# An involution block and a linear-attention block on one core: the loop over images is cut at another place, and the chains between the stages are reordered

## The chip, the cores and the metric

The kernel runs on one core of a Trainium2 chip. The metric is the device time of that core in microseconds for one execution; lower is better. Five engines work side by side, each on its own list of instructions, and wait for each other through semaphores: TensorE (PE, matmuls, with its weight loads listed as PEld), VectorE (DVE), ScalarE (ACT), GpSimd (POOL) and SyncE (SP), which issues most DMAs.

## The reference

Eight images of 256 channels and 128 x 128 pixels pass through two residual blocks, both on a group norm over 32 groups:

```python
# layer 0: involution; 9 weights for each pixel and group of 16 channels
xn = gn(x)
y  = w1 @ xn + b1; y = depthwise3x3(y) + bd; w = w2 @ y + b2
x  = x + sum over kh,kw of shift(xn, kh, kw) * w[group, kh, kw]
# layer 1: linear attention with 8 heads of 32 channels
xn = gn(x)
q, k = softplus(Wq @ xn + bq), softplus(Wk @ xn + bk);  v = Wv @ xn + bv
kv   = k @ v.T                       # per head, over all 16384 pixels
norm = 1 / (q . (sum(k) + eps))
x  = x + (q @ kv) * norm
```

All is in float32; the key projection is done in three float16 products that together keep float32's accuracy.

## The kernel before, in words

One image (16 MB) lies whole in SBUF, as `X`, 128 channels by 2 halves by 16384 pixels. The stages of one image are:

1. The involution, 32 blocks `s` of 4 rows. For each block ACT normalises (L407), PE makes the weights (L903 `y_of`, L924 `depthwise`, L938 and L941 `weights`) and turned copies of the pixels (L912 `fill`), DVE multiplies (L689), POOL adds (L351, L358, L363), PE turns the sums back and gathers them (L949), and DVE adds two rows at a time to X (L712 `add_rows`). ACT then reads every finished block of X twice for the sums of the second group norm (`sum_x1`, L455 the deviations from the old group mean, L458 their squares).
2. **Turn A**, from involution to attention: the second group norm. DVE adds up the sums (L736 to L743), PE averages over the groups (L882), DVE takes the deviation of each channel's mean and squares it, PE averages that (L885), DVE makes the variance (L580), ACT takes a logarithm and an exponential of it (L399, L401), and DVE refines the root (L586 to L595). What waits for it is `split_x` (L754 to L759), which makes the input of the key products (L1017, L1020).
3. The key pass, 64 pairs of rows. PE makes k and transposed pixels, ACT and DVE the softplus, PE adds k times x into two banks (`kx_add`, L1038).
4. **Turn C**, from the key pass to the output pass, the fold: DVE copies the banks out (L792), PE turns them (L1072, L1076), DVE copies again (L800, L801), PE multiplies with Wv (L1084, L1086), DVE masks the result (L804). `q_of` (L1065) makes the first block's query products, `q_relu` on DVE (L815) frees their banks.
5. The output pass, 32 blocks `t`: PE makes the queries of t+1 (L1065), the numerators and denominators of t (L1100) and turns block t-1 (`turn`, L1111); ACT makes the logarithm part of the softplus, POOL adds the two parts (L382), DVE does `q_relu`, `divide` (L822 and twice L827) and `add_output` (L837), SP stores the block and loads the next image's block into its place. DVE takes the statistics of each loaded block (L556). The last three blocks of the next image are loaded into `tail`, since their places in X are still in use, and are copied into X at the end (`place_tail`, L320).
6. **Turn B**, from the output pass to the next image's involution: the first group norm of the next image, with `groupnorm_start` (L566) and `groupnorm_end`.

Every engine runs `images`: a hardware loop (`Fori`, L242) over images 0 to 6 whose body is one whole image, from involution to output pass, and then image 7 written out behind it. So each engine jumps back from turn B to the start of an involution, six times. Inside a stage there are short loops of two blocks each. The order in each engine's list is the order of the code; nothing is scheduled by a planner. Waits are semaphore counts, such as `gn_in` (three steps for each norm), `gn_mm`, `gn_root` and `gn_ready`; `x_placed` tells DVE that the last three blocks are in X, and `ring_clear` tells ACT that a row of the ring is zero.

## Time and profile before

| | |
|---|---|
| median of 3 runs | 6878.6 us (6878.16 to 6878.9) |
| profiled execution: own time | 6879.9 us |
| profiled execution: span of the core | 6877.9 us |
| PE busy | 6503.7 us, 95% of the span |
| DVE busy | 5831.4 us, 85% |
| ACT busy | 4331.2 us, 63% |
| POOL busy | 3456.0 us, 50% |
| granted TensorE clock, mean | 0.98 of full |
| DMA | 286 MB, mean 42 GB/s |

Busy time says which engine works most of the span; it doesn't say what the few microseconds between two stages cost, which are read from the timeline. In a timeline each row is one instruction, or several alike that are merged, with the idle time of its engine before it in brackets and the engine and line that ended the idle time. The times are microseconds from the start of the span. A granted clock of 1.00 is 2.4 GHz, of 0.50 1.2 GHz; a figure between is a mean over a stretch that had both.

### The profile page before, as it was taken

To read this page: it belongs to the slowest core of one execution; us is meant where nothing else is said; L and a number is where in the kernel's file an instruction comes from. 1 tells how busy PE (TensorE), PEld (TensorE's weight loads), DVE (VectorE), ACT (ScalarE), POOL (GpSimd) and SP (SyncE) were. 2 spreads that over 40 slices of the span, in tenths; PEclk is the share of its full clock that TensorE was granted. 3 is DMA by queue.
4 is the path that set the end of the run, shared out by engine and by line. 5 is a ranking of instruction groups with operands and counts; after the bars stand their busy time and mean duration, and the time that the engine had idled before them with its cause. 6 is when DMAs were issued, how large, how long until landed. Compare 5 with 4: busy or idle time off the path is not lost.

```text
span 6877.9 us, 146968 instructions
## 1 busy us (share of the span) xinstructions
PE 6503.7 (95%) x43812; PEld 5332.2 (78%) x43812; DVE 5831.4 (85%) x8720; ACT 4331.2 (63%) x8225; POOL 3456.0 (50%) x3076
## 2 busy tenths in 40 slices
PE   4989999899999999999999999999999999999999
PEld 4878678786787867878678786787867877678776
DVE  7988889888898888988889888898788987889876
ACT  3766557666576666766667666675666756667565
POOL 4960369603695036940379404793047930489203
PEclk9999999999999999999999999999999999999999
DMA  3000320004200042000410005100051000500002
GB/s 103 0 4 0 122 83 0 4 0 131 74 0 4 0 140 65 0 4 0 152 54 0 4 0 160 45 0 4 9 162 34 0 4 12 169 24 0 3 9 89
DMA packets 149123, 286.46 MB, mean 42 GB/s; under 512 B 9445, under 2 KB 10474, under 8 KB 148970
## 3 DMA queue, kind: packets, MB, share of 16 engines
q1 hardware_dynamic: 143258, 273.57, 12.5%
q10 hardware_dynamic: 5712, 11.01, 0.5%
q8 instruction: 77, 1.26, 0.1%
q14 instruction: 76, 0.62, 0.0%
HBM read 139.32 MB, written 134.22 MB: 40 GB/s over the span
## 4 chain that ended last, share of the span: by engine, by line
PE 69%; POOL 13%; issue 11%; DVE 3%; DMA 1%; POOLq 1%; ACT 1%; DVEq 1%; SPq 0%; ACTq 0%
PE ps L1065 13%; PE ps L1038 13%; PE ps L1020 10%; POOL place L358 9%; PE ps L949 7%; PE ps L1100 6%; PE ps L924 4%; POOL arena L351 3%; PE ps L1028 3%; PE ps L1111 3%; PE ps L1017 2%; PE ps L941 2%; PE ps L903 2%; PE ps L912 2%; DVE arena L689 1%
## 5 line engine op out<-in xcount | busy, mean ns | idle before, releaser
L689 DVE TENSOR_TENSOR arena<-ps,arena 128x512 f32<-128x512 f32 (+2 forms) x2176 | 2368.8, 1153 | 1.4 <-issue 1.4
L382 POOL TENSOR_TENSOR arena<-arena 128x512 f32<-128x512 f32 x512 | 651.2, 1273 | 3033.3 <-DVE arena L815 2732.4
L358 POOL TENSOR_TENSOR place<-arena 128x768 f32<-128x768 f32 x1024 | 1870.8, 1827 | 39.4 <-DVE arena L689 29.9
L1038 PE MATMUL ps<-arena 128*128 128x257 f32 x4096 | 978.3, 381 | 13.4 <-DVE arena L769 13.1
L1065 PE MATMUL ps<-X,place 128*128 (+1 forms) x2048 | 936.8, 600 | 10.0 <-DVE arena L815 10.0
L949 PE MATMUL ps<-turns,place 128*128 128x128 f32 x6144 | 862.7, 277 | 78.4 <-POOL place L363 40.6
L1020 PE MATMUL ps<-wk_parts,arena 128*128 128x256 f16 x6144 | 826.0, 275 | 0.0
L1038 PEld LDWEIGHTS ps<-arena 128*128 128x128 f32 x4096 | 736.3, 190 | 100.7 <-DVE arena L769 16.7
L949 PEld LDWEIGHTS ps<-turns,place 128*128 128x128 f32 x6144 | 692.0, 141 | 147.0 <-POOL place L358 96.2
L351 POOL TENSOR_TENSOR arena<-w_last,arena 128x256 f32<-128x256 f32 x1024 | 638.7, 624 | 281.2 <-DVE w_last L681 281.2
L466 ACT ACTIVATE arena<-ps,k_unscale 128x512 f32<-128x512 f32 x512 | 352.2, 688 | 679.1 <-PE ps L1020 643.3
L949 PE MATMUL ps<-turns,arena 128*128 128x128 f32 x5120 | 729.1, 273 | 2.8 <-DVE arena L689 2.7
L924 PE MATMUL ps<-y,wdiag 128*128 128x256 f32 x3072 | 709.7, 380 | 3.7 <-ACT y L418 3.7
L466 ACT ACTIVATE arena<-ps,q_bias 128x512 f32<-128x512 f32 x512 | 347.9, 680 | 560.8 <-PE ps L1065 556.4
L470 ACT ACTIVATE arena<-arena 128x512 f32<-128x512 f32 x1024 | 647.0, 632 | 76.2
L472 ACT ACTIVATE arena<-arena 128x512 f32<-128x512 f32 x1024 | 646.7, 632 | 69.5
L1065 PEld LDWEIGHTS ps<-X,place 128*128 128x128 f32 x2048 | 373.8, 193 | 384.2 <-issue 372.2
L1020 PEld LDWEIGHTS ps<-wk_parts,arena 128*128 128x128 f16 x6144 | 606.2, 99 | 77.1
L949 PEld LDWEIGHTS ps<-turns,arena 128*128 128x128 f32 x5120 | 600.9, 142 | 30.6 <-issue 4.7
L924 PEld LDWEIGHTS ps<-y,wdiag 128*128 128x128 f32 x3072 | 563.3, 190 | 77.7 <-ACT y L418 7.5
L1100 PEld LDWEIGHTS ps<-arena 128*128 128x128 f32 x4096 | 499.8, 190 | 130.1 <-issue 118.6
L767 DVE TENSOR_SCALAR arena<-ps,k_unscale 128x512 f32<-128x512 f32 x512 | 384.5, 751 | 219.9 <-ACT arena L472 219.8
(123 smaller groups left out, 10223.1 us busy)
## 6 DMA issues: line engine op xcount, KB each, us to landing
out_dram<-X SPq DMA_DIRECT2D x256, 512.0 KB, 3.3
X<-x_in SPq DMA_DIRECT2D x235, 512.0 KB, 4.2
arena<-x_in ACTq DMA_DIRECT2D x21, 512.0 KB, 4.9
X<-arena SPq DMA_DIRECT2D x21, 512.0 KB, 4.2
place<-wqv_in SPq DMA_DIRECT2D x8, 512.0 KB, 3.6
arena<-wk_in SPq DMA_DIRECT2D x1, 256.0 KB
turns<-turns_in SPq DMA_DIRECT2D x1, 192.0 KB
w_s<-w2t_in SPq DMA_DIRECT2D x1, 144.0 KB
```

The source lines that it names most:

```text
L351: nc.gpsimd.tensor_tensor(prod[:, r, TAPS - 1, :].rearrange("p (g c) -> p g c", c=GC), w_last[:, r // 2, r % 2, :].unsqueeze(2).to_broadca ...
L358: ins = nc.gpsimd.tensor_tensor(sums[:, r % 2, :, :], prod[:, r, 0:KW, :], prod[:, r, KW:2 * KW, :], ALU.add)
L382: nc.gpsimd.tensor_tensor(q_sb[:, par, h, :], q_sb[:, par, h, :], q_act[:, par, h, :], ALU.add).then_inc(q_ready, 1)
L466: ins = nc.scalar.activation(dst, z, ACT.Abs, scale=scale, bias=bias)
L470: nc.scalar.activation(dst, dst, ACT.Exp, scale=-1.0)
L689: return nc.vector.tensor_tensor(prod[:, r, lo:lo + n, :].rearrange("p (r k) (g c) -> p r k g c", r=rows, c=GC), ps[:, W_BANK + r // 2, w: ...
L924: ins = mm(ps[:, Y2_BANK, 0:2 * COLS].rearrange("p (r c) -> p r c", r=2), wdiag[:, e, kw, :], y[:, par, e:e + 2, kw:kw + COLS], start=(e = ...
L949: return mm(ps[:, INV_BANK + r // 2, o:o + P], source, turns[:, k % KW, :], start=start, stop=stop, is_transpose=True)
L1020: ins = mm(z, x_parts[:, par, xp, h, t * P:(t + 1) * P], wk_parts[:, wp, h, :], start=False, stop=(h == 1 and xp == 1))
L1038: ins = mm(ps[:, KX_BANK + h, 0:XO], k_sb[:, par, t, h * P:(h + 1) * P], xt_sb[:, par, t, :], start=(first(u, 1) and t == 0), stop=(isinst ...
L1065: ins = mm(z, wqv[:, ih, h * P:(h + 1) * P], X[:, ih, bass.ds(t * BP, BP)], start=(ih == 0), stop=(ih == 1))
L1100: ins = mm(ps[:, NUM_BANK + c, h * NUM_COLS:(h + 1) * NUM_COLS], q_sb[:, par, h, c * P:(c + 1) * P], kv_w[:, h, :], start=True, stop=True)
```

## The change

The list of each engine but SP is cut at another place. Involution and attention are functions of their own; `both_blocks` does the involution of image 0, then loops over i = 0 to 6 with the attention of image i and the involution of image i+1, and then does the attention of image 7. The jump back lies between the last block of an involution and turn A. The last `add_rows` of an image belongs to the attention.

Turn A: for the last block (512 pixels) ACT takes only the squares; the plain sum is taken by DVE from X, in one reduction over 2 x 512 elements per partition. The group norm takes one product on PE in place of two: the sums of deviations and squares are averaged over the group, and the variance is the mean square minus the square of the mean deviation. The refinement of the root has three steps behind the first product in place of four, for both norms, and the negated mean is computed before ACT's result is waited for.

Turn C: PE makes `q_of(0, 0, 0)` before the last `kx_add` and `q_of(0, 0, 1)` right behind it; DVE does the first `q_relu` before it masks the fold's result; PE's wait for the mask stands before the first numerators and no longer before the second block's query products.

Turn B: block 31's reciprocals and quotients lie inside the waits of the group norm, its turn on PE lies behind the norm's two products, `add_output(30)` and `add_output(31)` come behind the norm, and SP asks for block 28 of the next image before it stores block 29. In image 7 `add_output(30)` comes before `divide(31)`. The bank of the norm's products is 0 in place of 2.

```diff
-        GN_BANK, SHIFT_BANK = 2, 6
+        GN_BANK, SHIFT_BANK = 0, 6
...
+        def both_blocks(eng, involution, attention):
+
+            involution(0)
+            with eng.Fori(0, IMAGES - 1) as i:
+                attention(i, False)
+                involution(i + 1)
+            attention(IMAGES - 1, True)
...
                 next_load(LOADS[1] - 1, 1)
+                next_load(LOADS[0] - 1, 0)
                 store(NB - TAIL, 1)
-                next_load(LOADS[0] - 1, 0)
...
-                    nc.scalar.activation(unread[:, :], xa, ACT.Identity, bias=gn_neg[:, h:h + 1],
-                                         accum_out=x1_sums[:, 0, h, bass.ds(b, 1)])
-                    act.drain()
+                    if not (isinstance(b, int) and b == NB - 1):
+                        nc.scalar.activation(unread[:, :], xa, ACT.Identity, bias=gn_neg[:, h:h + 1],
+                                             accum_out=x1_sums[:, 0, h, bass.ds(b, 1)])
+                        act.drain()
...
-            def groupnorm_end(n, meanwhile=None):
-
+            def groupnorm_end(n, first_wait=None, second_wait=None):
+
+                if first_wait is not None:
+                    first_wait()
...
                 nc.vector.tensor_tensor(gn_dev[:, :], gn_dev[:, :], gn_dev[:, :], ALU.mult).then_inc(gn_in, 1)
+                if second_wait is not None:
+                    second_wait()
                 dve.wait_ge(gn_mm, 2 * n + 2)
                 nc.vector.scalar_tensor_tensor(gn_var[:, :], ps[:, GN_BANK, 4:6], GN_EPS, gn_avg[:, :],
                                                ALU.add, ALU.add).then_inc(gn_in, 1)
-                if meanwhile is not None:
-                    meanwhile()
+                groupnorm_root(n)
+
+            def groupnorm_x1(n):
+
+                nc.vector.tensor_reduce(x1_tot[:, :, :], x1_sums[:, :, :, :], mybir.AxisListType.X, ALU.add).then_inc(gn_in, 2)
+                dve.wait_ge(gn_mm, 2 * n + 2)
+                far, square = ps[:, GN_BANK, 0:2], ps[:, GN_BANK, 2:4]
+                nc.vector.tensor_scalar(gn_dev[:, :], far, 1.0 / PIX, None, ALU.mult)
+                nc.vector.tensor_scalar(gn_avg[:, :], square, 1.0 / PIX, GN_EPS, ALU.mult, ALU.add)
+                dve.drain()
+                nc.vector.tensor_tensor(gn_mean[:, :], gn_mean[:, :], gn_dev[:, :], ALU.add)
+                nc.vector.tensor_tensor(gn_dev[:, :], gn_dev[:, :], gn_dev[:, :], ALU.mult)
+                dve.drain()
+                nc.vector.tensor_tensor(gn_var[:, :], gn_avg[:, :], gn_dev[:, :], ALU.subtract).then_inc(gn_in, 1)
+                groupnorm_root(n)
+
+            def groupnorm_root(n):
+
+                nc.vector.tensor_scalar(gn_neg[:, :], gn_mean[:, :], -1.0, None, ALU.mult)
                 dve.wait_ge(gn_root, n + 1)
-
                 nc.vector.tensor_tensor(gn_t[:, :], gn_r0[:, :], gn_r0[:, :], ALU.mult)
                 dve.drain()
-                nc.vector.tensor_tensor(gn_t[:, :], gn_t[:, :], gn_var[:, :], ALU.mult)
-                dve.drain()
-                nc.vector.tensor_scalar(gn_t[:, :], gn_t[:, :], -0.5, 1.5, ALU.mult, ALU.add)
-                dve.drain()
-                nc.vector.tensor_tensor(gn_rstd[:, :], gn_r0[:, :], gn_t[:, :], ALU.mult)
-                dve.drain()
-                nc.vector.tensor_scalar(gn_neg[:, :], gn_mean[:, :], -1.0, None, ALU.mult)
-                nc.vector.scalar_tensor_tensor(gn_shift[:, :], gn_mean[:, :], -1.0, gn_rstd[:, :],
-                                               ALU.mult, ALU.mult).then_inc(gn_ready, 1)
+                nc.vector.scalar_tensor_tensor(gn_t[:, :], gn_t[:, :], -0.5, gn_var[:, :], ALU.mult, ALU.mult)
+                dve.drain()
+                nc.vector.scalar_tensor_tensor(gn_rstd[:, :], gn_t[:, :], 1.5, gn_r0[:, :], ALU.add, ALU.mult)
+                dve.drain()
+                nc.vector.tensor_tensor(gn_shift[:, :], gn_neg[:, :], gn_rstd[:, :], ALU.mult).then_inc(gn_ready, 1)
...
-                add_rows(NB - 1, 1)
+
+            def attention(i, last):
+                add_rows(i, NB - 1, 1)
+                dve.drain()
+                ends = x1_sums[:, 0, :, NB - 1]
+                nc.vector.tensor_reduce(ends, X[:, :, PIX - BP:PIX], mybir.AxisListType.X, ALU.add)
+                dve.drain()
+                nc.vector.scalar_tensor_tensor(ends, gn_mean[:, :], -float(BP), ends, ALU.mult, ALU.add)
+                dve.drain()
                 dve.wait_ge(x1_summed, NB * (i + 1))
-                nc.vector.tensor_reduce(x1_tot[:, :, :], x1_sums[:, :, :, :], mybir.AxisListType.X, ALU.add)
-                dve.drain()
-                nc.vector.tensor_scalar(x1_tot[:, :, :], x1_tot[:, :, :], 1.0 / PIX, None, ALU.mult)
-                dve.drain()
-                nc.vector.tensor_tensor(x1_sq[:, :], x1_tot[:, 0, :], x1_tot[:, 0, :], ALU.mult)
-                nc.vector.tensor_tensor(mean_var[:, :, 0], x1_tot[:, 0, :], gn_mean[:, :], ALU.add)
-                dve.drain()
-                nc.vector.tensor_tensor(mean_var[:, :, 1], x1_tot[:, 1, :], x1_sq[:, :], ALU.subtract).then_inc(gn_in, 1)
-                groupnorm_end(2 * i + 1)
+                groupnorm_x1(2 * i + 1)
...
                 nc.vector.tensor_copy(kxt_sb[:, :, :].rearrange("p h m -> p (h m)"), ps[:, FOLD_BANK + 1, :]).then_inc(fold_in, 1)
+                q_relu(0, 0)
                 dve.wait_ge(fold_mm, 2 * i + 2)
...
-                for t in (NB - 2, NB - 1):
-                    if t == NB - 2:
-                        q_relu(NB - 1, 1)
-                    divide(t, t % 2)
-                    add_output(t - 1)
-                    if not last:
-                        for b in ((NB - 6, NB - 5) if t == NB - 2 else (NB - 4,)):
-                            stat_loaded(i + 1, b, b // 2, b % 2)
+                q_relu(NB - 1, 1)
+                divide(NB - 2, 0)
+                add_output(NB - 3)
                 if not last:
+                    for b in (NB - 6, NB - 5, NB - 4):
+                        stat_loaded(i + 1, b, b // 2, b % 2)
                     groupnorm_start()
-                if last:
-                    add_output(NB - 1)
+
+                    def first_wait():
+                        reciprocals(NB - 1)
+                        dve.drain()
+
+                    def second_wait():
+                        dve.wait_ge(out_mm, NB * (i + 1) - 2)
+                        quotient(NB - 1, 1, 0)
+                        quotient(NB - 1, 1, 1).then_inc(ratio_ready, 1)
+
+                    groupnorm_end(2 * i + 2, first_wait, second_wait)
+                    add_output(NB - 2)
                 else:
-                    groupnorm_end(2 * i + 2, lambda: add_output(NB - 1))
-
-            images(dve, image)
+                    add_output(NB - 2)
+                    divide(NB - 1, 1)
+                add_output(NB - 1)
+
+            both_blocks(dve, involution, attention)
...
+            def groupnorm_x1(n):
+
+                pe.wait_ge(gn_in, 3 * n + 2)
+                mm(ps[:, GN_BANK, 0:4], gmean[:, :], x1_tot[:, :, :].rearrange("p s h -> p (s h)"),
+                   start=True, stop=True).then_inc(gn_mm, 2)
...
-                kx_add(PAIRS - 1, 1)
                 q_of(0, 0, 0)
+                kx_add(PAIRS - 1, 1)
+                q_of(0, 0, 1)
+
...
-                q_of(0, 0, 1)
                 pe.wait_ge(fold_in, 3 * i + 2)
...
-                pe.wait_ge(fold_in, 3 * i + 3)
-
                 def numerators(t, par):
 
                     pe.wait_ge(q_ready, 2 * (NB * i + t) + 2)
-                    if not first(t, 1):
+                    if first(t, 1):
+                        pe.wait_ge(fold_in, 3 * i + 3)
+                    else:
                         pe.wait_ge(ratio_ready, NB * i + t)
                     for c in range(BR):
                         for h in range(HALVES):
...
-                turn(NB - 1, 1)
                 if not last:
                     groupnorm(2 * i + 2)
-
-            images(pe, image)
+                turn(NB - 1, 1)
+
+            both_blocks(pe, involution, attention)
```

DVE at turn B, before: from the last quotients (L827) over the norm to the jump back (L242) and the next image's first memset (L730). `stats`, `mean_var` and the names with gn_ belong to the norm, X<-ps is `add_output`.

```order
L827 TENSOR_TENSOR arena<-ps,rden 128x4x128
L837 TENSOR_TENSOR X<-ps,X 128x2x512 [waits out_mm]
...
L566 BN_AGGR mean_var<-stats 128x2 x2
...
L580 SCALAR_TENSOR_TENSOR gn_var<-ps,gn_avg 128x2 [waits gn_mm]
L837 TENSOR_TENSOR X<-ps,X 128x2x512 [waits out_mm]
...
L595 SCALAR_TENSOR_TENSOR gn_shift<-gn_mean,gn_rstd 128x2
L242 REGISTER_ALU
L242 COMPARE_AND_BRANCH
L730 MEMSET arena 128x256
```

The same place after the change; L857 are the quotients, L577 the statistics' sums, L875 both calls of `add_output`.

```order
L577 BN_AGGR mean_var<-stats 128x2 x2
L852 REGISTER_ALU
L853 RECIPROCAL rden<-ps 128x32 [waits num_mm]
...
L591 TENSOR_TENSOR gn_dev<-gn_dev 128x2
L907 REGISTER_ALU
L857 TENSOR_TENSOR arena<-ps,rden 128x4x128 [waits out_mm]
L857 TENSOR_TENSOR arena<-ps,rden 128x4x128
...
L595 SCALAR_TENSOR_TENSOR gn_var<-ps,gn_avg 128x2 [waits gn_mm]
...
L623 TENSOR_TENSOR gn_shift<-gn_neg,gn_rstd 128x2
L875 TENSOR_TENSOR X<-ps,X 128x2x512 [waits out_mm] x2
L757 MEMSET arena 128x256
```

The quotients moved from before the norm into it, both additions moved behind it, and no jump is left at this place.

PE at turn C, before: from the last `kx_add` (L1038) over the fold (L1072 to L1086) to the second block's query products (L1065 with waits).

```order
L1038 MATMUL ps<-arena 128x257 x3
L1065 MATMUL ps<-X,place 128x512 x2
L1070 ISA
L1072 MATMUL ps<-turns,arena 1x128 [waits fold_in]
...
L1076 MATMUL ps<-turns,arena 128x128 x4
L1065 MATMUL ps<-X,place 128x512 x2
...
L1086 MATMUL ps<-bv_row,arena 128x128
L1091 REGISTER_ALU
L1062 REGISTER_ALU [waits fold_in]
L1065 MATMUL ps<-X,place 128x512 [waits q_relu_ready]
```

The same after the change: L1092 is `kx_add`, L1117 are the query products, L1126 to L1139 the fold, L1152 the numerators.

```order
L1117 MATMUL ps<-X,place 128x512 x2
L1088 REGISTER_ALU
L1092 MATMUL ps<-arena 128x257 [waits kt_evac,k_ready]
L1092 MATMUL ps<-arena 128x257 x3
L1117 MATMUL ps<-X,place 128x512 x2
L1124 ISA
L1126 MATMUL ps<-turns,arena 1x128 [waits fold_in]
...
L1139 MATMUL ps<-bv_row,arena 128x128
L1114 ISA
L1117 MATMUL ps<-X,place 128x512 [waits q_relu_ready]
...
L1152 MATMUL ps<-arena 128x132 [waits fold_in]
```

Both halves of the first block's query products stand ahead of the fold, and the wait for the masked fold moved from the second block's query products to the numerators.

## Rows read from the trace of the kernel before

**Rows 1.** The page, part 4: shares of the span along the chain that ended last.

```profile
PE 69%; POOL 13%; issue 11%; DVE 3%; DMA 1%; POOLq 1%; ACT 1%; DVEq 1%; SPq 0%; ACTq 0%
```

**Rows 2.** Waits, whole run: engine line waited for: us in total, times, longest us.

```profile
PE ps L903 <- ACT xn L407: 36.7, 8, 5.0
DVE arena L730 <- issue: 22.1, 6, 3.7
```

**Rows 3.** Timeline, turn A of image 0: start us, us, engine line op out<-in xcount [idle before <-releaser].

```profile
460.81 0.69 DVE L712 TENSOR_TENSOR X<-ps,X 128x512 f32<-128x512 f32 x1 [2.68 <-PE ps L949]
...
465.04 0.29 DVE L736 TENSOR_REDUCE x_tot<-x_sums 128x4 f32<-128x128 f32 x1 [3.53 <-ACT unread L458]
...
466.17 0.59 PE L882 MATMUL ps<-mean_var,gmean 128*128 128x4 f32 x2 [5.39 <-DVE mean_var L743]
...
468.17 0.16 DVE L580 SCALAR_TENSOR_TENSOR gn_var<-ps,gn_avg 128x2 f32<-128x2 f32 x1 [0.68 <-PE ps L885]
...
468.88 0.16 DVE L586 TENSOR_TENSOR gn_t<-gn_r 128x2 f32<-128x2 f32 x1 [0.54 <-ACT gn_r L401]
...
470.17 0.74 DVE L754 TENSOR_SCALAR arena<-X,gn_rstd,gn_shift 128x256 f32<-128x256 f32 x2
...
472.23 0.39 PE L1017 MATMUL ps<-k_parts,ones_bf 96*128 96x256 bf16 x1 [4.10 <-DVE arena L759]
```

**Rows 4.** Groups of instructions by line: x count, busy us, mean ns, idle before.

```profile
L636 DVE TENSOR_REDUCE w_max<-arena 128x1 f32<-128x512 f32 x1 | 0.7, 686 | 0.0
```

**Rows 5.** Timeline, turn B from image 0 to image 1.

```profile
921.28 2.46 DVE L556 BATCH_NORM_STATS2 stats<-X 128x6 f32<-128x512 f32 x4
...
926.49 1.29 DVE L556 BATCH_NORM_STATS2 stats<-X 128x6 f32<-128x512 f32 x2
...
929.81 0.59 PE L882 MATMUL ps<-mean_var,gmean 128*128 128x4 f32 x2 [2.00 <-DVE mean_var L566]
...
931.89 1.21 DVE L837 TENSOR_TENSOR X<-ps,X 128x1024 f32<-128x1024 f32 x1
...
934.04 0.15 DVE L595 SCALAR_TENSOR_TENSOR gn_shift<-gn_mean,gn_rstd 128x2 f32<-128x2 f32 x1
...
935.02 2.93 ACT L407 ACTIVATE xn<-X,gn_shift,gn_rstd 128x512 f32<-128x512 f32 x4 [2.54 <-DVE gn_shift L595]
...
936.59 1.98 PE L903 MATMUL ps<-xn,w_s 128*64 128x256 f32 x8 [4.82 <-ACT xn L407]
...
946.69 0.19 DVE L681 COPY w_last<-ps 128x32 f32<-128x32 f32 x1 [8.51 <-PE ps L941]
```

**Rows 6.** The page, part 6: DMA issues, KB each, us from issue to landing.

```profile
out_dram<-X SPq DMA_DIRECT2D x256, 512.0 KB, 3.3
...
X<-arena SPq DMA_DIRECT2D x21, 512.0 KB, 4.2
```

**Rows 7.** Timeline, turn C of image 0, from key pass to output pass.

```profile
719.18 2.00 PE L1038 MATMUL ps<-arena 128*128 128x257 f32 x8 [1.64 <-DVE arena L769]
...
723.85 1.88 PE L1065 MATMUL ps<-X,place 128*128 128x512 f32 x4
...
724.39 0.67 DVE L801 COPY arena<-ps 128x512 f32<-128x512 f32 x1
...
727.68 0.49 DVE L804 TENSOR_TENSOR arena<-ps,headmask 128x128 f32<-128x128 f32 x2 [2.62 <-PE ps L1086]
...
728.88 5.40 PE L1065 MATMUL ps<-X,place 128*128 128x512 f32 x8 [1.24 <-DVE arena L815]
...
735.91 3.60 PE L1065 MATMUL ps<-X,place 128*128 128x512 f32 x8
```

**Rows 8.** Windows around turn C: busy us (x count) by engine, granted clock, DMA share.

```profile
722.00:729.00 7.00, 5.76 (x28) 3.22 (x27) 2.86 (x9) 3.90 (x6) 0.09 (x1) 1.00 0.00 1
729.00:733.00 4.00, 4.00 (x6) 1.68 (x7) 0.65 (x2) 0.80 (x2) 2.39 (x2) 0.57 0.84 256
```

**Rows 9.** Timeline, the end of image 7.

```profile
6872.36 1.06 PE L1111 MATMUL ps<-turns,arena 128*128 128x128 f32 x8 [2.16 <-DVE X L837]
```

71 lines of the change are left out of this document (38 added, 33 removed).

## The prediction

> **What bounds the kernel now.** I read the page first. The chain that ended last lies on PE for 69% of the span, with 11% of "issue", time in which nothing is waited for that the profile shows [rows 1]. PE is busy for 95% of the span, so a stage in full flow has little to give; what is left are places where PE stands. The list of waits names them: PE's first product of an involution waits for ACT 8 times, 36.7 us in all [rows 2]. Such waits come once per image, so I took the timeline of image 0 at its three turns.
>
> Turn A [rows 3]: PE has nothing from 460.78 (466.17 less the 5.39 of idle) to the first key product at 472.23, but for two tiny norm products. Here one chain sets the time: last `add_rows`, four ACT passes (461.50 to 465.04), DVE's small steps, two products, ACT's root, DVE's refinement, `split_x`. Turn B [rows 5] is the same from the last statistics at 926.49 to 936.59. Turn C [rows 7] has two holes, 1.64 us before the last `kx_add` and 1.24 us before the second block's queries. Whatever shortens a turn's chain moves all that comes later, since PE runs nearly without holes between turns and the same chains restart the stage: so these microseconds count in full, 8 times for A and C and 7 times for B.
>
> **Turn A, shortened chain.** Four ACT passes take 3.54 us, two take 1.77. Beside them DVE now sums 2 x 512 elements. A reduction over 512 took 0.686 us [rows 4], over 128 0.29 [rows 3], so 1.03 ns an element and 1.2 us for 1024; with one small step and drains 1.6 us, just under ACT's 1.77. Gain 1.77. (Were DVE the later one by its bound, a reduction at twice that price, 1.1 us of it would be lost.)
>
> From the reduction (465.04) to the variance (468.17) it took 3.13 us. The two products took 0.63 each with hand-over, the three DVE steps between them 0.74 together, so 0.25 a step. Now: reduction and hand-over 0.34, one product 0.63, two steps 0.55: 1.52, gain 1.6. The root chain, 468.88 to 470.17, loses one step, and the negated mean now lies in ACT's shadow: gain 0.3. Together 3.65 us, nothing being added behind them.
>
> **Turn A, the jump.** The jump back to the loop's start costs DVE 3.7 us of idle each of 6 times, 22.1 in all, with nothing waited for [rows 2]. It now stands before the last `add_rows`, at images 1 to 6. Cover: DVE waits 2.68 us for PE there [rows 3], and before that executes an addition of 0.69 behind which the jump can already be read. Uncovered: between 0.3 (3.7 less 3.37) and 1.0 (3.7 less 2.68); I take 0.5. PE jumps too, after its last gather at 460.78, and has the product of the norm at about 464.1 (465.04 less 1.77, plus 0.5 and 0.34). Before, its jump was hidden in 4.82 us of idle [rows 5], so it costs between nothing and 4.82; at DVE's 3.7 PE would be ready at 464.5, at 3.3 on time; I take 0.1 of loss, bounds 0 and 1.5. ACT's jump lies in its wait for the last addition. Turn A: 8 x 3.65 less 6 x 0.6 = 25.6 us.
>
> A rule speaks against all that is said of the jump. The Trainium skill (Advanced Engine Details and Errata, Control Flow Timing) gives about 108 ns for a compare-and-branch, so where it stands should not matter. The trace disagrees with 3.7 us at this long loop's end. By the rule turn A would give 3.6 us more than I say and turn B, without its jump's share below, 5 less.
>
> **Turn B.** Block 28's statistics started at 926.49, though those before ended at 923.74 [rows 5]: the 2.75 us between held block 31's reciprocals and quotients and `add_output(30)`. They move. Block 28 has to be loaded by then; its load now starts 3.3 us after its own store instead of behind the store of block 29, and lands some 3 us earlier, just in time. Statistics end at 925.03 and the first product, 2.03 later as before, at 927.06. Then 0.63 for it, 0.7 for the steps to 928.4, and the second product to 929.05; DVE's two quotients (0.65 each) run from 928.4 to 929.7 and hold the variance back by 0.65. Variance, ACT's two and DVE's four steps take 0.16, 0.55 and 0.9: `gn_shift` ends at 931.3 instead of 934.19. ACT starts at once at 931.35; before, it started at 935.02, 0.83 after `gn_shift`, still in its own jump. Its first two passes feed PE 1.57 later, 932.9.
>
> But PE has `turn(31)` in front now, and this needs bank space that `add_output(30)` frees. That is behind `gn_shift`: 931.3 + 1.2 = 932.5. The turn takes 1.06 at full clock [rows 9], up to 2.1 at half; I take 1.2. So `y_of` starts at 933.75, not 936.59: gain 2.84, six times, and 2.0 before image 7, where there was no jump. Turn B: 19.0 us. Its bounds: 1.9 less per turn if the turn runs slow and the quotients hold more, 0.85 more if nothing queues behind `turn(31)`.
>
> What is late next: `add_output(31)` ends at 935.0 (before 933.1), and its store and the copy of the last block into X take 3.3 + 4.2 us [rows 6], to 942.6. DVE's first multiplication needs it; that started at 946.7 [rows 5], now 943.9. Still 1.3 us of cover, less any contention of five transfers within 8 us.
>
> **Turn C.** `q_of(0, 0, 0)` (1.8 us, half of 3.60 [rows 7]) now fills the hole of 1.64 before the last `kx_add`, which is 0.1 to 0.2 late. The fold's second part waited until `q_of(0, 0, 1)` ended at 725.73; now it starts when DVE's copy ends, 724.39 + 0.67 = 725.06, and takes the same 1.9 us, to 727.1. DVE's first `q_relu` lies in that time, so the second block's queries start there and not at 728.88: gain 1.7.
>
> And there is the clock. Those 8 matmuls took 5.40 us, the next 8 took 3.60 [rows 7]; over 729 to 733 the granted clock was 0.57, before it 1.00 [rows 8]. PE had been idle for 1.24 us and had run small products. Its idle time from 717.5 on falls from 2.9 to 1.1 us (a new hole before 725.06). Either the dip goes (1.8 us more) or it stays. I take half, 0.9. Turn C: 8 x 2.6 = 20.8 us; ends 13.6 and 28.
>
> **The rest.** The end of image 7: `add_output(30)` now lies before the quotients, so the 2.16 us that PE waited before `turn(31)` [rows 9] become the 2.75 of rows 5 and some hand-over: a loss of 0.7. The first norm of image 0 gains 0.3. SyncE's own loop, the short loops and the steady blocks stay as they are; bank 0 for the norm collides with nothing, its last reader (`q_relu`) is done.
>
> Sum: 25.6 + 19.0 + 20.8 + 0.3 - 0.7 = 65.0 us. The profiled execution took 6879.9, 1.3 more than the median of the runs: 6814.9, or 6813.6 against the median. I say **6814**.
>
> **Rivals.**
> - The gains are eaten in part. Turn C's dips stay (7.2 less), both jumps at turn A show in full (another 0.5 + 1.4 for 6 turns: 11 less), the copy of block 31 comes 1 us late at 7 turns (7 less): about 6839. For it: the covers are thin. Against: each has its own cover, and they are independent.
> - More than forecast. All dips go (7.2 more), the jump is read fully in the shadow of the additions (3.6 more): about 6803. For it: the hole just before the dip is gone.
> - Slower: the granted clock. PE restarts after each turn at half clock, and the 4 us at 0.57 cost 1.8 us [rows 8, 7]. If the changed idle pattern kept the clock low for longer, each further microsecond at half costs about 0.45. Decisive from 65 / 15 = 4.3 us per turn, so from 10 us more of half clock at each of the 15 turns A and B; with 13 us more it is 6814 + 15 x 13 x 0.45 = about 6902. Against it: PE's idle time gets shorter everywhere.
> - The change does nothing: the first blocks of each stage were paced by something that doesn't move (DVE's ring, the loads). Then 6875 or so. Against it: both stages restart from the very chain that is cut.
>
> **Chances.** Forecast 0.62 (its own range 6806 to 6826), eaten in part 0.20, more 0.13, slower 0.03, nothing 0.02. The range 6798 to 6838 takes in the first three nearly whole. A measurement of this kernel can tell 0.2%, 14 us, from no change: faster 0.95, same 0.02, slower 0.03.
>
> **What would show it.** In turn A one norm product instead of two; DVE's reduction near 1.2 us and ended before ACT's passes; 7.1 us from the last `add_rows`' end to the first key product at images 0 and 7 (10.7 before); in images 1 to 6 an idle of 3.1 to 3.7 us on DVE before that `add_rows`. In turn B ACT starting within 0.1 us of `gn_shift`'s end, and 12.5 us from the start of the last blocks' statistics (921.28) to `y_of`, 15.3 before. In turn C the second block's queries within 0.1 us of the fold's last product, and 3.6 us long where the clock held. I am wrong if the stretches between the turns grow by more than a microsecond, or if PE waits in a turn for something not named here.

## The result: 41.5 us less, and where they are

The changed kernel takes 6837.25 us (median of 4 runs, 6830.88 to 6837.4) against 6878.75 of the kernel before on the same chip: ratio 0.9937, 95% interval 0.992 to 0.9954. The forecast was 6814, its range 6798 to 6838. The direction and most of the mechanisms are right; a third of the gain is missing. The profiled execution is the fastest of the four (6830.9, span 6829.0) and is compared with the one profiled before (6879.9, span 6877.9): 49.0 us less, 48.9 by the spans.

I cut both traces at the same instructions of PE and summed each stage. "Turn A" is from the start of the last gather product to the first key product, "turn B" from the start of the last numerator product to the next `y_of`, "turn C" from the start of the last `kx_add` product to the first numerators.

| us in all | before | after | difference | forecast |
|---|---|---|---|---|
| start to first `y_of` | 87.1 | 84.1 | -3.0 | -0.3 |
| 8 involutions | 2991.25 | 2984.44 | -6.8 | 0 |
| 8 turns A | 94.3 | 85.9 | -8.4 | -25.6 |
| 8 key passes | 1984.7 | 1987.1 | +2.4 | 0 |
| 8 turns C | 106.5 | 89.6 | -16.9 | -20.8 |
| 8 output passes | 1505.8 | 1505.8 | 0 | 0 |
| 7 turns B | 99.4 | 82.0 | -17.4 | -19.0 |
| end behind the last numerators | 8.8 | 10.0 | +1.2 | +0.7 |

Turn A is the one that failed. By image it was 11.7 to 11.9 at all 8; now it is 8.4, 11.6, 11.5, 11.6, 11.6, 11.7, 11.5 and 8.1. Images 0 and 7, at which no engine jumps, have the whole gain; images 1 to 6 have 0.2 us of it.

The changed kernel's turn A at image 0, which answers to [rows 3] (timeline: start us, us, engine line op, tiles, shape, and in brackets the idle before and what ended it):

```profile
460.38 0.69 DVE L700 TENSOR_TENSOR X<-ps,X 128x512 f32<-128x512 f32 x1 [3.61 <-PE ps L1001]
...
461.17 1.22 DVE L766 TENSOR_REDUCE x_sums<-X 128x2 f32<-128x1024 f32 x1
...
462.91 0.29 DVE L601 TENSOR_REDUCE x_tot<-x_sums 128x4 f32<-128x128 f32 x1 [0.28 <-ACT unread L467]
...
463.34 0.56 PE L936 MATMUL ps<-x_tot,gmean 128*128 128x4 f32 x2 [3.00 <-DVE x_tot L601]
...
464.55 0.16 DVE L610 TENSOR_TENSOR gn_var<-gn_avg,gn_dev 128x2 f32<-128x2 f32 x1
...
465.25 0.16 DVE L617 TENSOR_TENSOR gn_t<-gn_r 128x2 f32<-128x2 f32 x1 [0.46 <-ACT gn_r L409]
...
466.22 0.73 DVE L781 TENSOR_SCALAR arena<-X,gn_rstd,gn_shift 128x256 f32<-128x256 f32 x2
...
468.28 0.40 PE L1071 MATMUL ps<-k_parts,ones_bf 96*128 96x256 bf16 x1 [4.38 <-DVE arena L786]
```

The same turn at image 1, on PE and DVE:

```profile
1297.48 1.49 PE L1001 MATMUL ps<-turns,place 128*128 128x128 f32 x6
1305.22 0.59 PE L936 MATMUL ps<-x_tot,gmean 128*128 128x4 f32 x2 [6.25 <-issue]
```

```profile
1299.00 0.69 DVE L700 TENSOR_TENSOR X<-ps,X 128x512 f32<-128x512 f32 x1 [3.56 <-PE ps L1001]
...
1301.53 0.28 DVE L601 TENSOR_REDUCE x_tot<-x_sums 128x4 f32<-128x128 f32 x1 [0.28 <-ACT unread L467]
1305.84 0.16 DVE L604 TENSOR_SCALAR gn_dev<-ps 128x2 f32<-128x2 f32 x1 [4.03 <-PE ps L936]
```

DVE's sums start at 1301.53, as planned: 2.53 us behind the start of the last `add_rows`, as at image 0. They are ready at 1301.8. PE's product comes at 1305.22. Nothing that the profile shows held it ("issue"), and the list of waits has this six times, 37.4 us in all:

```profile
PE ps L936 <- issue: 37.4, 6, 6.3
...
PE ps L936 <- DVE x_tot L601: 6.0, 2, 3.0
```

Part 3 of the page shows what PE did instead (queue, kind: packets, MB, share). The kernel before, then the changed one:

```profile
q8 instruction: 77, 1.26, 0.1%
```

```profile
q8 instruction: 83, 1.36, 0.1%
```

Six fetches of code more, of 16 KB each (1.36 MB by 83), for six jumps. In the trace PE's branch record lasts from 1297.3 to 1301.0, with one fetch of this queue at 1298.31; its wait for the sums is met at 1301.9, and a second fetch begins at 1302.91. The first product is issued 2.3 us later, and a third fetch begins at 1306.48. It is alike at all six jumps. My theory from here: the jump's target lies so close to the end of its block of code that the next block must be fetched before the product, in full view.

Turn C, after, at image 0 and at image 2, on PE ([rows 7] before):

```profile
720.26 0.71 PE L1137 MATMUL ps<-place,arena 128*128 128x128 f32 x4 [1.10 <-DVE arena L838]
...
722.37 3.70 PE L1117 MATMUL ps<-X,place 128*128 128x512 f32 x8
```

```profile
2405.19 0.71 PE L1137 MATMUL ps<-place,arena 128*128 128x128 f32 x4 [1.10 <-DVE arena L838]
...
2407.76 6.53 PE L1117 MATMUL ps<-X,place 128*128 128x512 f32 x8
```

The same work in the same order, 3.70 us or 6.53. The granted clock was 1.00 around the first and 0.54 around the second (windows: stretch, length, busy by engine, clock, DMA share, GB/s):

```profile
723.00:729.00 6.00, 6.00 (x28) 3.61 (x27) 2.17 (x4) 3.78 (x6) 1.70 (x2) 1.00 0.75 248
...
2408.00:2414.00 6.00, 6.00 (x8) 2.47 (x9) 1.10 (x3) 1.95 (x3) 0.54 (x2) 0.54 0.69 225
```

Five images have turn C at 9.96 us, three at 13.26; before it was 13.3 at all. So either 3.36 us or 0.06: nothing in between.

Turn B, after, from image 0 to 1 ([rows 5] before):

```profile
913.15 3.65 DVE L567 BATCH_NORM_STATS2 stats<-X 128x6 f32<-128x512 f32 x6
...
922.71 0.16 DVE L623 TENSOR_TENSOR gn_shift<-gn_neg,gn_rstd 128x2 f32<-128x2 f32 x1
922.79 1.22 DVE L875 TENSOR_TENSOR X<-ps,X 128x1024 f32<-128x1024 f32 x1
922.91 2.93 ACT L415 ACTIVATE xn<-X,gn_shift,gn_rstd 128x512 f32<-128x512 f32 x4 [0.94 <-DVE gn_shift L623]
924.15 1.94 PE L1163 MATMUL ps<-turns,arena 128*128 128x128 f32 x8 [3.35 <-DVE X L875]
...
926.02 1.98 PE L955 MATMUL ps<-xn,w_s 128*64 128x256 f32 x8
...
935.66 0.19 DVE L716 COPY w_last<-ps 128x32 f32<-128x32 f32 x1 [8.03 <-PE ps L993]
```

ACT starts 0.04 us after `gn_shift`, where it was 0.83. `turn(31)` ran at half clock, 1.94 us where I had taken 1.2. From the statistics' start to `y_of` it is 12.87 us; 12.5 were forecast, 15.3 before.

### The profile page after: what moved, and what is told of

Its sections match the earlier page's. It is cut to its first block, busy times and chain, and to the rows that moved or that the text cites. A ratio compares the mean times of both kernels' runs of the same rounds, so it can differ in the third digit from the quotient of the medians.

```text
span 6829.0 us, 146865 instructions
## 1 busy us (share of the span) xinstructions
PE 6497.2 (95%) x43796; PEld 5331.3 (78%) x43796; DVE 5835.1 (85%) x8688; ACT 4310.1 (63%) x8193; POOL 3451.9 (51%) x3076
## 3 DMA queue, kind: packets, MB, share of 16 engines
q1 hardware_dynamic: 143258, 273.57, 12.5%
q8 instruction: 83, 1.36, 0.1%
## 4 chain that ended last, share of the span: by engine, by line
PE 72%; POOL 11%; issue 10%; DVE 3%; DVEq 1%; DMA 1%; POOLq 1%; ACT 0%; SPq 0%; ACTq 0%
PE ps L1117 13%; PE ps L1092 13%; PE ps L1074 10%; POOL place L365 8%; PE ps L1001 8%; PE ps L1152 7%; PE ps L976 5%; PE ps L1082 3%; PE ps L1163 3%; POOL arena L358 3%; PE ps L993 3%; PE ps L955 2%; PE ps L1071 2%; PE ps L964 2%; DVE arena L724 2%
## 5 line engine op out<-in xcount | busy, mean ns | idle before, releaser
L1092 PE MATMUL ps<-arena 128*128 128x257 f32 x4096 | 977.5, 381 | 0.6 <-DVE arena L796 0.5
L1117 PE MATMUL ps<-X,place 128*128 (+1 forms) x2048 | 932.0, 597 | 0.0
L1092 PEld LDWEIGHTS ps<-arena 128*128 128x128 f32 x4096 | 736.2, 190 | 90.9 <-DVE arena L796 7.2
L1117 PEld LDWEIGHTS ps<-X,place 128*128 128x128 f32 x2048 | 373.0, 192 | 370.6 <-issue 369.1
L1152 PEld LDWEIGHTS ps<-arena 128*128 128x128 f32 x4096 | 499.8, 190 | 130.4 <-issue 119.0
```

What stands on the lines that cost most here:

```text
L1092: ins = mm(ps[:, KX_BANK + h, 0:XO], k_sb[:, par, t, h * P:(h + 1) * P], xt_sb[:, par, t, :], start=(first(u, 1) and t == 0), stop=(isinst ...
L1117: ins = mm(z, wqv[:, ih, h * P:(h + 1) * P], X[:, ih, bass.ds(t * BP, BP)], start=(ih == 0), stop=(ih == 1))
L1152: ins = mm(ps[:, NUM_BANK + c, h * NUM_COLS:(h + 1) * NUM_COLS], q_sb[:, par, h, c * P:(c + 1) * P], kv_w[:, h, :], start=True, stop=True)
```

## The experiments

Times are medians in us, ratios against the kernel before on the same chip (its medians there: 6878.1 to 6880.5). Stages are cut as in the table.

**e1_pad.** Does the place of the jump's target in the code matter?

```
             pe.wait_ge(w_max_in, 1)
+            for _ in range(3):
+                mm(ps[0:1, GN_BANK, 0:P], w_max[:, :], ident, start=True, stop=True)
```

> The changed kernel with three extra products on PE in its first lines, ahead of the first norm (12 more instructions of code, under 2 us of time, once). Everything that PE executes in the loop is the same, but its code, the loop's first instruction too, lies 12 instructions further on. Theory A: at images 1 to 6 of the changed kernel PE loses 3.2 us in turn A (11.6 us from last gather to first key product instead of 8.4) because the jump lands just before the end of a block of instructions, so that a second block is fetched in full view (the row: PE ps L936 after 6.3 us of issue, and two fetches of 16 KB, at 1298.3 and 1302.9). With 12 instructions more the target lies early in a block: turn A falls to about 8.4 at images 1 to 6, the time by 6 x 3.2 = 19 us, to about 6818. Rival B: the 6.3 us are the price of PE's jump back as such, or of the short wait and the two-cycle restart behind it: turn A stays at 11.6 and the time at 6837.

6819.94, ratio 0.991 (0.9895 to 0.9925). Turn A is 8.09 to 8.20 at all 8 images, 65.2 us in all. Fetches of q8: 77 again. PE now waits for the sums, eight times 3.0, and no "issue":

```profile
PE ps L936 <- DVE x_tot L601: 23.9, 8, 3.0
```

Theory A holds. The jump's own 3.3 to 3.8 us are hidden here, at no cost to the turn. Behind each jump q8 has two fetches here and three in the changed kernel. The second begins 4.9 to 5.5 us after the branch record's start here and 5.2 to 5.6 there, so at about the same time; but here the norm's product has gone out by then, at 4.3 to 4.4 us, and there it comes 2.2 to 2.5 us behind that fetch. Turn C had the drop at five images here, in the changed kernel's profile at three: 6.6 us that the time has beside it.

**e8_pad256.** The control: more padding, of just one block.

```
+            for _ in range(64):
+                mm(ps[0:1, GN_BANK, 0:4], w_max[:, :], ident[:, 0:4], start=True, stop=True)
```

> The changed kernel with 64 small products (256 instructions of code) at PE's start, where the run before had 3 (12 instructions) and won turn A back. 256 instructions of 64 bytes are just one fetch of 16 KB, so the loop's first instruction lies at the same place within its block as in the changed kernel. Theory A (place within the block decides): turn A is again 11.5 to 11.7 us at images 1 to 6 and 8.2 at images 0 and 7, PE's first product of the norm has about 6.3 us of issue; time 6837 or up to 15 us more for the start. Rival (any displacement or the few us at the start shift a phase that decides): turn A stays at 8.1 to 8.2, time about 6820 to 6830.

6831.41, ratio 0.9929 (0.9913 to 0.9946). Turn A at images 1 to 6 is 11.2 to 11.9 again, 8.20 at images 0 and 7, and the wait is back:

```profile
PE ps L936 <- issue: 37.5, 6, 6.7
```

Fetches: 84, the 83 and one for the longer start. So it is the place within the block, not displacement as such. One packet more for 256 more instructions of PE also says that q8 carries PE's code. Turn C had a half value once, 11.60, with a drop half as long.

**e12_chain.** The shortened chains alone, on the kernel before (ACT's two passes, DVE's sum of the last rows, one product of the norm, the shorter root).

```
-                groupnorm(2 * i + 1)
+                groupnorm_x1(2 * i + 1)
```

> The kernel before with only the shortened normalisation chains: two of ACT's four last passes gone, DVE's sum of the last rows beside them, one product of the norm instead of two, one step less at the root. The loop stays before the involution, the order in turns B and C stays. The forecast's term: 3.65 us at each of 8 images, turn A from 11.8 to 8.15, and 0.2 to 0.3 at turn B's root, which ACT's jump hides at images 1 to 6. So -29 us, -1 for the first norm and what is left: 6849 to 6851. If turn A falls by the same at all 8 images, the loss at 6 of them in the changed kernel belongs to the jump alone. Rival: PE's clock, low over turn A, falls longer since the same products lie closer, and gives 0.5 us or more back in the key pass (it grows from 248.2).

6852.52, ratio 0.9961 (0.9947 to 0.9974): 28.0 us less. Turn A is 8.14 to 8.35 at all 8 images, 66.2 in all, the key passes 1984.0 in all against 1984.7, so they give nothing back. The forecast's 29.2 for this term measured 28.2.

**e3_cutonly.** The cut of the loop alone, on the kernel before.

```
-            images(pe, image)
+            both_blocks(pe, involution, attention)
```

> The kernel before with only the cut of the loop moved to between involution and key pass. Theory A: turn A grows where the jump now stands, at images 1 to 6, by 2.5 us if PE needs 6.3 us there as in the changed kernel (its first norm product came 4.6 us after the last gather before), by 0.5 if its code falls in a better place; turn B loses the 0.83 us that ACT's jump and the rest of DVE's stood open, 6 times. Total +10 us at most (6889), or -2 (6877). The forecast priced turn A at +0.6 and turn B at -0.8 to -1.0 each: 6876 to 6878. Told apart by turn A at images 1 to 6 against images 0 and 7.

6879.92, ratio 0.9999 (0.999 to 1.0008): nothing. Turn A is 12.4 to 13.0 at images 1 to 6 and 11.7 to 11.9 at the two others (+5.4 us in all), turn B 13.5 to 13.7 where it was 14.2 to 14.5 (-4.2). q8 has 83 fetches here too. There are three fetches behind each jump, as in the changed kernel. I read it so that in the old long chain most of the second fetch lay beside ACT's four passes; the forecast's net (6876 to 6878) is not told apart from this by the total.

**e2_oldcut.** The other way round: the changed kernel without the cut.

```
-            involution(0)
             with eng.Fori(0, IMAGES - 1) as i:
+                involution(i)
                 attention(i, False)
-                involution(i + 1)
-            attention(IMAGES - 1, True)
+            involution(IMAGES - 1)
+            attention(IMAGES - 1, True)
```

> The changed kernel with the loop cut at the old place, before an image's involution; all else as changed. Theory A (the jump at its new place eats turn A's gain at images 1 to 6): turn A goes from 11.6 to 8.4 there, -19 us. But turn B gets the jumps back: PE's stands behind turn(31) with nothing to hide it, 3.3 to 3.7 us more at 6 images, +20 to +22 us, and ACT's jump lies in its wait for gn_shift. Total about 6837 to 6840, so near no difference, with the stretches changed against each other. Rival B (turn A's 3.2 us come from something else in the new chain): turn A stays at 11.6 and the time is about 6857. The forecast's own view (the jump costs little at turn A, and much is gained by taking it out of turn B): turn A +-0.6, time 6850 or more.

6824.99, ratio 0.9923 (0.9909 to 0.9936): 12 us below the changed kernel, where I had expected the same. The two ratios' intervals overlap, and the profiled executions are 6.3 us apart, so the stages say more than the totals. Turn A is 8.2 everywhere, as theory A says. Turn B is 13.7 to 14.4, 2.4 more than after, and 11.6 before image 7, where nothing jumps. ACT, then PE, then DVE come late from the jump. PE's row names ACT, but ACT's first passes were done by 929.4; PE's branch record lasts from 927.45 to 931.16:

```profile
927.76 2.93 ACT L415 ACTIVATE xn<-X,gn_shift,gn_rstd 128x512 f32<-128x512 f32 x4 [2.62 <-issue]
```

```profile
931.33 1.97 PE L955 MATMUL ps<-xn,w_s 128*64 128x256 f32 x8 [2.06 <-ACT xn L415]
```

```profile
933.31 0.27 DVE L757 MEMSET arena<- 128x256 f32 x1 [2.78 <-issue]
```

The involutions are longer than after, 2993.9 us in all against 2984.4. Against that, turn C had no drop at all. Without its luck there the old cut would lie near the expected 6837; with turn A mended the new cut is worth 22 to 24 us (e5 below, in which turn C has no drop either).

**e4_fold.** Turn C's edits alone, on the kernel before (`q_of(0, 0, 0)`, `kx_add`, `q_of(0, 0, 1)`, fold).

```
+                q_of(0, 0, 0)
                 kx_add(PAIRS - 1, 1)
+                q_of(0, 0, 1)
```

> The kernel before with only the edits between key pass and queries: the first block's first query half ahead of the last kx_add, its second ahead of the fold, its ReLU ahead of the fold's last wait. The loop stays where it was. Theory: the 3.36 us per image are had only where PE's clock no longer drops over the second block's queries; where it drops, nothing (in the changed kernel 5 images against 3). So 6879 less 3.36 for each image without the drop, between 6852 and 6879, about 6862. Rival (the forecast's): 1.7 us from order alone at every image, and 1.8 more without the drop: 6851 to 6865. They are told apart by the images with the drop: 13.3 us from last kx_add to first numerators by the theory, 11.6 by the rival.

6854.14, ratio 0.9963 (0.995 to 0.9977): 26.0 less. All 8 images have a turn C of 9.96 us, none has the drop. So this run bears out the 3.36 with the clock held; it had no image to show the rival wrong. That rests on the three images of the changed kernel and the five of e1, which have 13.25 and not 11.6.

**e5_fill.** e1 with the hole before the fold's second part filled.

```
                 ins.then_inc(fold_mm, 1)
+                mm(ps[:, KT_BANK + 1, :], wqv[:, 0, 0:P], X[:, 0, 0:BP], start=True, stop=True)
                 pe.wait_ge(fold_in, 3 * i + 2)
```

> The padded kernel (turn A mended) with one product more in turn C, at each image: a 128x512 product into a PSUM bank that nobody reads, in the 1.10 us in which PE waits for DVE's copy before the fold's second part. It computes nothing that is used. Theory: the clock drops at the second block's queries since PE stood 1.10 us and ran only tiny products just before; with the hole filled turn C is 9.96 us at all 8 images (the padded kernel had 13.26 at 5 of them), so -5 x 3.3 = -16.5 us, about 6803. The product takes 0.85 to 0.95 and costs nothing at full clock. Rival 1: the drop follows from something else (the fixed time between two drops, or the key pass's own load), and the same 3 to 5 images stay at 13.3: 6820. Rival 2: it delays the fold by its own length: +0.0 to +0.9 x 8.

6800.81, ratio 0.9886 (0.987 to 0.9903), 19 below e1. The clock no longer drops there: all 8 turns C are 9.96, and the five kernels below that were built on it have 9.96 at 8 of 8 as well. The product costs nothing:

```profile
722.27 1.02 PE L1135 MATMUL ps<-X,place 128*128 128x512 f32 x2
723.54 0.71 PE L1140 MATMUL ps<-place,arena 128*128 128x128 f32 x4 [0.24 <-DVE arena L838]
...
725.65 3.70 PE L1119 MATMUL ps<-X,place 128*128 128x512 f32 x8
```

**e6_yfirst.** e5 with `turn(31)` behind `y_of(0)`; it is issued in `involution(i + 1)`.

```
                         y_of(s + 2, par)
+                        if s == -2 and last_turn is not None:
+                            last_turn()
```

> As the padded and filled kernel, with the order on PE in turn B changed: y_of(0) of the next image before turn(31) instead of behind it. Theory: y_of(0) comes when ACT's first block is ready, 1.5 us earlier (924.5 instead of 926.0), so turn B is 10.2 us instead of 11.7. But turn(31) is then 0.8 us later, and with it add_output(31), the last store and the copy back into X; DVE's first multiplication waited for that or for PE's weights within half a microsecond, so the involution stage grows by 0.5 to 1.5. Net between -1.0 x 7 and +0.3 x 7. Forecast's view: the cover of the copy was 1.3 us (it measured otherwise if the stage grows by more than 0.2 us).

6801.13, ratio 0.9887 (0.9871 to 0.9904): no change against e5. Turn B falls from 11.68 to 10.14, and the involution grows from 372.5 to 374.1, by the same 1.5. `turn(31)` gates the next stage in either order: DVE's `add_output(31)` and clearing of the ring come behind it, ACT's copy into the ring waits for that, and at the end the copy back into X has become the limit at two of the seven turns (one is shown) and lands at most 0.4 us before DVE goes on at the others:

```profile
936.53 0.19 DVE L716 COPY w_last<-ps 128x32 f32<-128x32 f32 x1 [6.30 <-DMA X<-arena]
```

**e7_end.** e5 with the last image's end in its old order.

```
                 else:
-                    add_output(NB - 2)
                     divide(NB - 1, 1)
+                    add_output(NB - 2)
```

> As the padded and filled kernel, with the order at the last image's end as before: divide(31) before add_output(30). Theory: the end behind the last numerators goes from 10.04 us back to 8.8 to 9.0, -1.1 us once, under what the times can tell (it is read from the trace); rival: the 1.2 us come from the clock being low over the last turn (1.50 us in place of 1.06), then the end stays at 9.6 or more.

6800.13, ratio 0.9885 (0.9869 to 0.9902). The end is 8.82 us again (e5: 9.97): the order, not the clock.

**e9_warmB, e10_warmA, e11_warmAB.** e7 with unread products in turn B's holes, in turn A's, in both.

```
+            def filler(count, bank):
+                for _ in range(count):
+                    mm(ps[:, bank, 0:KW * P], ident, turns[:, :, :].rearrange("p k n -> p (k n)"), start=True, stop=True)
```

> As the kernel with the restored end (padded, turn C filled), with products that nobody reads in turn B's holes on PE: four 128x384 ones in the 3.55 us ahead of the norm's first product, four in the 3.35 us ahead of turn(31). 384 columns take 0.69 us at full clock (0.92 for 512). Question: how much of a turn is the half clock alone, which the forecast took as given. In turn B it is low for 10.2 us from 922.3, and turn(31) takes 1.94 us in place of 1.06, y_of(0) 1.98 in place of 1.08. Theory (the clock follows PE's own standing still, as turn C showed): with the holes filled it stays, turn(31) and y_of take 1.06 and 1.08, turn B falls from 11.69 to about 10.8, and the involution's first blocks by up to 2 us more: -1.0 to -3.0 at 7 turns, 6779 to 6793. Rival: the clock falls nevertheless, the second four then take 5.5 us and hold turn(31) by 2.2 us: +15 us, about 6815.

6793.48, ratio 0.9875 (0.986 to 0.989). Turn B is 10.81 at all 7 turns. The clock over 922 to 928 was 1.00; in e5 it was 0.50 over the like stretch, 924 to 930:

```profile
920.77 2.83 PE L928 MATMUL ps<-turns 128*128 128x384 f32 x8
924.46 1.07 PE L1171 MATMUL ps<-turns,arena 128*128 128x128 f32 x8 [0.87 <-DVE X L875]
925.46 1.08 PE L962 MATMUL ps<-xn,w_s 128*64 128x256 f32 x8
```

The involutions did not get shorter in all (2984.0 against 2983.3 in e7), for two reasons. DVE's first step of an image that needs PE's weights (L716, just ahead of the first multiplication) now waits for the copy back into X at all 7 turns (waits: us in total, times, longest):

```profile
DVE w_last L716 <- DMA X<-arena: 53.9, 7, 8.3
```

And at 5 of the 7 the clock fell for 3.4 us after all, some 14 to 15 us behind `y_of`, so that the stage's second block took 14.2 to 14.3 us where it otherwise takes 13.0 to 13.1 (e7 had this at 1 of 7). The window over this drop at image 1, its clock 0.50:

```profile
939.80:943.20 3.40, 3.40 (x10) 2.69 (x10) 3.40 (x4) 0.00 (x0) 3.40 (x3) 0.50 0.00 0
```

At the two images without it, 2 and 4, the involution is 371.1 to 371.2, some 1.3 shorter than e7's without such a drop. So -6.7 in all, near the smaller end of the expected gain.

> As the same kernel with such products in turn A's holes instead: one each ahead of the gathers of the last block's first two rows (holes of 1.08 and 0.82 us), two ahead of the third's (1.83), three behind the norm's product (4.38). The jump's own idle of 3.2 us can't be filled. Theory: the low stretch of 3.4 us over the last gathers (they take 1.16 to 1.54 us in place of 0.82 to 0.88) goes, which is worth 1.0 to 1.8 us at images 1 to 6; behind the jump the clock is low anyway in part, and the three products neither help nor hurt: -5 to -15 us, about 6790. Rival: they run at half clock and hold the first key product: +0 to +1 us each, 6800 to 6808.

6776.3, ratio 0.9851 (0.9836 to 0.9867): 24 below e7, more than I had expected. 19.9 of it are in the key passes (1988.9 to 1969.0, 2.5 each), which start at full clock: in e7 half clock reached some 6 us into them. Another 5.5 are in the involutions. The queue q8 has 77 packets, so no fetch came or went. The key products at image 1, first the kernel with filled turn A, then the changed kernel's:

```profile
1300.28 3.77 PE L928 MATMUL ps<-turns 128*128 128x384 f32 x6
1304.80 0.28 PE L1085 MATMUL ps<-k_parts,ones_bf 96*128 96x256 bf16 x1 [0.74 <-DVE arena L786]
1304.92 0.82 PE L1088 MATMUL ps<-wk_parts,arena 128*128 128x256 f16 x6
```

```profile
1310.37 1.49 PE L1074 MATMUL ps<-wk_parts,arena 128*128 128x256 f16 x6
```

> Both at once. If the turns are independent, the gains add: about 6770 to 6785. Should the granted clock react to more load by falling elsewhere, the key pass and the steady blocks (248.2 and 188.22 us) grow and the sum is lost.

6775.31, ratio 0.985 (0.9836 to 0.9863): the gains don't add. Turn B is 11.44 at 5 of 7 turns, since the clock fell once in the fillers (4.52 us in place of 2.83), and turn A is 9.87 and 9.65 at images 1 and 2, with two fetches of q8 there that start within 0.8 us of each other and a branch record of 4.8 to 5.0 us. The output passes are as before (188.22 each) and every drop lies in a turn or within 18 us behind it, but the key passes are 3.3 us longer in all than in e10: at five images turn A's half clock reaches 1.1 to 1.6 us into them. This and e10 are the fastest kernels of the study, 103 to 104 us below the kernel before and 61 to 62 below the changed one; the unread products are part of that time.

## Why the prediction was right in direction and 23 us off

- **The shortened chain: right.** Taken at 3.65 us, measured 3.5 in e12. ACT's part: from the start of the last `add_rows` to the totals 4.23 before, 2.53 now, 1.70 for 1.77. From there to the variance 3.13 and now 1.64: 1.49 for 1.6. Root to `split_x` 1.29 and 0.97: 0.32 for 0.3. DVE's reduction took 1.22 for 1.2, beside ACT.
- **The jump: this step failed.** "At 3.3 on time; I take 0.1 of loss, bounds 0 and 1.5." With 0.5 for DVE's jump that made 0.6 a turn, 3.6 us in all. Measured are 19.8: the turns A of the changed kernel less those of e12, which has the same chain and no jump there.
  - DVE's part was nothing, below its bound of 0.3. Its idle before the last `add_rows` is 3.56 us at image 1 and 3.61 at image 0, where nothing jumps, and PE ends both. ACT's jump was hidden, as said.
  - All of it is PE's. At image 0 PE's product follows the start of DVE's totals by 0.43 us. At image 1 they start at 1301.53, so the product was due at 1301.96; it came at 1305.22, 3.3 us late.
  - The jump itself was hidden, as I had summed: its record ends at 1301.0, and e1 has the jump and the whole gain. I priced the jump and not what follows it. What was missing is a second fetch in full view, and the jump's distance to a block's end decides whether it is in view (e1: 77 fetches and 8.1 us; e8: 84 and 11.6).
  - My bound came from turn B, where the jump had shown itself in no row because it lay in 4.82 us of idle; from that I should have kept 4.82 as the end. One of the signs that I had named for being wrong, PE waiting in a turn for something not named, came true.
  - The Trainium skill (Runtime: NRT & Kernel Launch, Instruction fetch mechanics) says that code comes in blocks of 16 KiB and that a taken branch breaks the sequential prefetch. The trace agrees, with 16 KB a packet and one fetch that begins 0.9 to 1.2 us into each of the six branch records. That the next block isn't fetched along with the target's is what e1 and e8 together show. The Trainium skill's figure that I had cited (Advanced Engine Details and Errata, Control Flow Timing), some 108 ns for a compare-and-branch, holds for none of the far jumps of PE, ACT and DVE: PE's branch record alone lasts 3.3 to 3.8 us in the changed kernel. Only POOL's comes near, with 0.23 to 0.28 us from the branch to its next instruction.
- **Turn B: nearly right,** 2.6 us a turn for 2.84 where the jump went, and 1.8 for 2.0 before image 7 (1.9 in e2). `turn(31)` at half clock, the lower bound that I had named, took 0.74 more than I gave it; the rest came somewhat earlier than summed. What comes late next was named rightly, and its cover was sized rightly: the copy back into X lands 0.5 to 1.4 us before DVE goes on at L716, where 1.3 were forecast.
- **Turn C: the size near, its make-up wrong.** 2.6 a turn was forecast, as 1.7 from the order and half of 1.8 from the clock. The order alone gives 0.06: where the clock falls, it now stays down for 6.8 us in place of 3.4 and takes back what the order gave. With it held, the whole is 3.36. So the mean of 2.1 comes from five images of eight, which is how the clock happened to fall and nothing that I had worked out.
- **The end:** a loss of 1.2 for 0.7, by the order (e7).
- **Not foreseen:** 6.8 us less in the involutions. They lose 1.3 on average at images 1 to 7: the half clock from turn B lasts 10.2 us in place of 13.7, and its second drop in the stage's second block, 1.2 to 1.3 us each, comes at 1 of these images in place of 3. Image 0 gained such a drop and is 2.4 us longer, which is another of the signs named for being wrong. That the clock is the whole cause is not shown. The start is 3.0 us shorter; that isn't the change's, since it differs by as much between kernels with the same start (87.8 in e5, 84.7 in e9).
- **The 23 us:** the stages of the trace are 16.1 short of the forecast: 17.2 in turn A, 3.9 in turn C, 2.4 in the key passes, 1.6 in turn B and 0.5 at the end, less 6.8 and 2.7 that were not foreseen. The other 7.4 lie between the executions: the changed kernel's profiled one is 6.4 below its median, the one before 1.1 above. The 6.4 are what two more drops in turn C would cost; no second trace shows it, so that stays open. That 6837.25 still lies in the range, 0.75 us from its end, is luck: the bound for PE at the jump was 1.5 us, and it cost 3.3.
- **The chances:** "eaten in part", about 6839, came nearest to the time, but not by its sum. Of its three causes the dips stayed at 3 of 8 images, the jumps cost 3.3 us a turn and not the 2.5 that it gave them, all of it on PE, and the copy didn't come late.

## What to carry to other kernels

Cut a loop where every engine that jumps has a wait longer than its jump and one fetch more; then look at each engine's idle time put down to "issue" behind the cut, and at the packets of the instruction queues before and after: one more per turn of the loop on the busy engine means that a few instructions of padding are worth trying. Where a short chain restarts a full engine, its price is also the half clock behind it: a product that nobody reads, short enough for its hole even at half clock, is a test of that which costs a line. Read the next stage too: in e9 the clock held in the filled turn and fell behind it.

## What the runs showed of the hardware that was not expected

- A far jump in this kernel: mostly 3.3 to 3.9 us in PE's branch record (up to 4.3 in e2 and 5.0 in e11), 2.6 on ACT, 2.8 to 4.0 on DVE where it stood open (e2, the kernel before, e12), but 0.23 to 0.28 on POOL, in every kernel. A target near its block's end adds 3.3 us on PE.
- Moving PE's code by 12 instructions changes the kernel by 17 us, 0.25%, with the same work but for three small products at the start; a comparison of two kernels at this size has that in it.
- The granted clock fell after holes of 1.10 us amid small products in 12 of 24 turns C of three kernels (3 of 8 in the changed one, 5 in e1, 4 in e8), in none of 16 in e2 and e4, with the same hole, and in none of 48 with the hole filled (e5 to e7, e9 to e11). In the involution's second block it fell at image 0 and one of images 1 to 7 in the changed kernel and in e7, at five of them in e9. What decides among the unfilled ones is not shown.
- Half clock at the key pass's start cost 2.5 us at each image, though the expectation for e10 had put it at nothing.
